# Four first blocks of H go through the first chunk of d together; the clock warm-up reads a constant of the framework

## The chip, the cores and the metric

The kernel runs on one core of a Trainium2 chip. The metric is the device time of one execution in microseconds. Its engines here are TensorE (matmuls; loading the stationary operand is shown apart, as PEld), VectorE (DVE in the rows), ScalarE (ACT), GpSimd (POOL) and SyncE (SP), which issues most transfers. ScalarE issues a few transfers too.

## The reference

x is 2 x 1024 x 256 and passes through a mixture of experts and then through a modulated 256 x 256 product:

```
shared = gelu(x @ sw1 + sb1) @ sw2 + sb2                     # d = 256 -> H = 1024 -> 256
for the 2 of 4 experts that the gate picks for each batch:
    y = gelu(x @ ew1[e] + eb1[e]) @ ew2[e] + eb2[e]          # masked for some segments
x = x + shared + sum of (gate weight * mask * y)
x = x + (normalized weight, scaled by the condition) applied to x seen as 256 x 1024
```

The gate needs means of x over three segments of the tokens, so its result is known only some way into the shared part. That is why the shared part comes first.

## The kernel before

**Tiles.** A step is one half of one batch's tokens (512 columns) with one pair of weights; there are 12 steps. The first four are the shared weights on the four halves (groups 0 to 3), the others two experts for each batch. H is cut into 8 blocks of 128, d into 2 chunks of 128 (`c`). A block of H is one PSUM bank (`hid0` to `hid3` in turn) of 128 x 512.

**Split operands.** Every operand is split into a high part (`_hi`, a cast) and a low part (`_lo`, the operand less its high part), and each product is three matmuls: hi x hi, hi x lo, lo x hi. A block of the first layer is 2 chunks x 3 = 6 matmuls, and a block of the second layer also 6, into two banks (`mlp`). ScalarE makes the high parts of weights and of most of x, VectorE the low parts and the first high part of x (L726).

**Order on TensorE.** For block n the first layer is issued, then the second layer of block n - 3 (`LAG = 3`). Between them ScalarE applies gelu to block n (L532) and VectorE splits the result into `h_hi` (L780) and `h_lo` (L782), which the second layer waits for (`h_ready`). Block n takes the bank of block n - 4. The first three blocks have orders of their own: `first_of_all` for block 0 and `first_low_last` for blocks 1 and 2, which put the matmuls that need a low part of the weights last. Ahead of them are 8 warm-up matmuls on a tile of ones (`warm`), each recorded as two; VectorE writes that tile at L747, and TensorE and ScalarE wait for it.

**Order of transfers.** SyncE issues x of group 0 chunk by chunk (L289), the second and third piece of the first weights (L292, `W1_CHUNKS`), the first piece of the second weights (L293), and then, each behind the landing of an earlier one, the rest (L298, L300). ScalarE issues the first piece of the first weights (block 0, both chunks of d, 128 KB, L444) and the small inputs (L445). A table load and a gelu on one column of `warm` follow (L447), then its casts.

**Tables.** What ScalarE and VectorE do behind the gelu or the split of each block is written in two tables `after`, by (step, block).

Of the kernel before, what the change touches and what calls it, by code (L numbers as in the profile page):

```python
# [75 lines left out]

W1_CHUNKS = [(0, 1), (1, 2), (2, 4), (4, 6), (6, 8)]
W2_CHUNKS = [(0, 2), (2, 4), (4, 6), (6, 8)]
CHUNK1_OF = [next(k for k, (a, z) in enumerate(W1_CHUNKS) if a <= j < z) for j in range(HC)]
CHUNK2_OF = [next(k for k, (a, z) in enumerate(W2_CHUNKS) if a <= j < z) for j in range(HC)]  # L80
# [17 lines left out]
def build(nc, xt, w1s, w1e, w2s, w2e, b1e, small, mod_it, mod_oi, cond_rep, squares, out):  # L98
    with ExitStack() as ctx:
        def sb(name, shape, dt=F32):  # L100
            return ctx.enter_context(nc.sbuf_tensor(name, shape, dt))

        def sem(name):
            return ctx.enter_context(nc.semaphore(name))
# [63 lines left out]
        norm = sb("norm", [P, B * DC])  # L168
        warm = sb("warm", [P, P])
        table_warm = sb("table_warm", [P, 1])  # L170
# [4 lines left out]
        x0_landed = [sem(f"x0_landed{c}") for c in range(DC)]  # L175
        x_landed = [None] + [sem(f"x_landed{g}") for g in range(1, GROUPS)]
        sw1_landed = [sem(f"sw1_landed{k}") for k in range(len(W1_CHUNKS))]
        sw2_landed = [sem(f"sw2_landed{k}") for k in range(2)]
# [7 lines left out]
        dve_step = sem("dve_step")  # L186
        warm_ready = sem("warm_ready")
# [3 lines left out]
        x_lo_ready = [sem(f"x_lo_ready{g}") for g in range(GROUPS)]  # L191
        sw1_hi_ready = [sem(f"sw1_hi_ready{k}") for k in range(len(W1_CHUNKS))]
        sw1_ready = [sem(f"sw1_ready{k}") for k in range(len(W1_CHUNKS))]
# [74 lines left out]
        def hid_bank(n):  # L268
            return hid[n % (HID_RING if n < HC * T_LAST else 2)]

        def last_cols(r):
            return slice(r * D, (r + 1) * D)
# [14 lines left out]
        def _(sp):  # L287
            for c in range(DC):
                sp.dma_start(acc[:, 0, c], xt[:, 0, c]).then_inc(x0_landed[c], 16)  # L289
            for k in (1, 2):  # L290
                a, z = W1_CHUNKS[k]
                sp.dma_start(w1_raw[:, a:z], w1s[:, a:z]).then_inc(sw1_landed[k], 16)  # L292
            sp.dma_start(w2_raw[:, 0:2], w2s[:, 0:2]).then_inc(sw2_landed[0], 16)  # L293

            for k in (3, 4):
                a, z = W1_CHUNKS[k]
# [13 lines left out]
            for n in range(1, LOADS):  # L310
                e = experts[n - 1]
                with nc.allow_non_contiguous_dma(reason="eight numbers for each partition"):
                    sp.dma_start(b1[:, n, :], b1e[bass.ds(e, 1)].rearrange("e p j -> p (e j)")).then_inc(b1_landed, 16)
                if n == 1:
                    for k in range(len(W1_CHUNKS)):
# [238 lines left out]
        def _(dve):  # L554
# [203 lines left out]
            after = {(0, 0): [(low_w2, 0)], (0, 1): [(low_w1, 3)], (0, 2): [(low_w2, 1)], (0, 3): [(low_w1, 4)],  # L758
                     (0, 4): [(low_w2, 2)], (0, 5): [(low_x, 1)], (0, 7): [(low_w2, 3)],
# [54 lines left out]
        def _(pe):  # L814
            def warm_up(count):
                for _ in range(count):
                    nc.tensor.matmul(hid[0][:, 0:P], warm[:], warm[:], start=True, stop=True)  # L817

# [49 lines left out]

            pe.wait_ge(warm_ready, 1)
            warm_up(WARM_UPS)  # L870


# [9 lines left out]
            def first(n, kind=None):  # L882
# [4 lines left out]
                if j == 0:  # L887
                    if grp > 0:
                        pe.wait_ge(x_hi_ready[grp], DC)
                    for ready in x0_hi_ready if grp == 0 else ():  # L890
                        pe.wait_ge(ready, 1)
# [15 lines left out]

            def first_of_all():
                to = hid_bank(0)[:]
                pe.wait_ge(sw1_hi_ready[0], 1)  # L910
                pe.wait_ge(x0_hi_ready[0], 1)
                nc.tensor.matmul(to, w1_hi[:, 0, 0, 0], x_hi[:, 0, 0], start=True, stop=False)  # L912
                pe.wait_ge(x_lo_ready[0], 1)
                nc.tensor.matmul(to, w1_hi[:, 0, 0, 0], x_lo[:, 0, 0], start=False, stop=False)  # L914
                pe.wait_ge(x0_hi_ready[1], 1)
                nc.tensor.matmul(to, w1_hi[:, 0, 0, 1], x_hi[:, 0, 1], start=False, stop=False)  # L916
                pe.wait_ge(sw1_ready[0], 1)
                for c in range(DC):
                    nc.tensor.matmul(to, w1_lo[:, 0, 0, c], x_hi[:, 0, c], start=False, stop=False)  # L919
                pe.wait_ge(x_lo_ready[0], DC)  # L920
                nc.tensor.matmul(to, w1_hi[:, 0, 0, 1], x_lo[:, 0, 1], start=False, stop=True).then_inc(hidden_ready, 1)  # L921


            def first_low_last(n):
                to = hid_bank(n)[:]
                pe.wait_ge(sw1_hi_ready[CHUNK1_OF[n]], 1)
                for c in range(DC):
                    nc.tensor.matmul(to, w1_hi[:, 0, n, c], x_hi[:, 0, c], start=(c == 0), stop=False)  # L928
                    nc.tensor.matmul(to, w1_hi[:, 0, n, c], x_lo[:, 0, c], start=False, stop=False)  # L929
                pe.wait_ge(sw1_ready[CHUNK1_OF[n]], 1)  # L930
                for c in range(DC):
                    last = nc.tensor.matmul(to, w1_lo[:, 0, n, c], x_hi[:, 0, c], start=False, stop=(c == DC - 1))  # L932
                last.then_inc(hidden_ready, 1)

# [46 lines left out]
            for n in range(HC * len(STEPS)):  # L981
# [84 lines left out]
```

## Time and profile before

| | us |
|---|---|
| time, median of 3 runs (lowest, highest) | 270.55 (270.48, 270.58) |
| time of the profiled execution | 270.89 |
| its span, from the first to the last instruction | 269.1 |
| TensorE busy in it | 265.2 |
| ScalarE, VectorE, GpSimd busy | 115.0, 190.6, 23.1 |

The span is what the profile covers; 1.79 us of the profiled execution's time lie around it. Matmuls are pipelined, so the record of a 128 x 512 matmul (0.39 us) is longer than the step from one to the next, and steps are read from the starts or ends of records that follow one another. In the chain of waits each piece counts only the time that it adds. A weight load is recorded apart and lies ahead of its matmul.

### The profile page before, as it was taken

How to read it: one execution, taken by the hardware profiler on the slowest of the kernel's cores; microseconds unless marked ns; L12 is line 12 of the kernel's file. 1: busy time of each engine (PE TensorE's matmuls, PEld its weight loads, DVE VectorE, ACT ScalarE, POOL GpSimd, SP SyncE). 2: the span in 40 equal slices, each digit the busy share in tenths (PEclk: the TensorE clock that was granted, in tenths of full speed). 3: DMA queues.
4: the chain of work that ended last, by engine and by line, in shares of the span. 5: the costliest groups of instructions: out<-in, count | busy, mean ns of one | idle time of the engine just before them, and what ended most of it. 6: DMA issues, size and time to landing. Idle time of an engine off the chain costs nothing.

```text
span 269.1 us, 3805 instructions
## 1 busy us (share of the span) xinstructions
PE 265.2 (99%) x1276; PEld 227.3 (84%) x1276; DVE 190.6 (71%) x406; ACT 115.0 (43%) x212; POOL 23.1 (9%) x60
## 2 busy tenths in 40 slices
PE   8999999999999999999999999999999999999995
PEld 7888888888888888888888888889999988888995
DVE  4788888666997379856468658558989576539365
ACT  4673232222565655354544422247524331276650
POOL 3400000488300000000100000000000000000000
PEclk9999999999999999999999999999999999999999
DMA  6870000006113401240000431300020400140404
GB/s 210 254 284 0 1 0 2 0 1 262 51 22 136 156 4 47 113 159 0 4 2 0 160 118 44 136 25 0 2 80 40 121 2 4 79 158 0 158 4 156
DMA packets 8384, 20.17 MB, mean 75 GB/s; under 512 B 1568, under 2 KB 4384, under 8 KB 7328
## 3 DMA queue, kind: packets, MB, share of 16 engines
q1 hardware_dynamic: 7920, 19.42, 20.5%
q8 instruction: 23, 0.38, 0.6%
q10 hardware_dynamic: 432, 0.30, 0.3%
q14 instruction: 9, 0.07, 0.1%
HBM read 15.52 MB, written 4.19 MB: 73 GB/s over the span
## 4 chain that ended last, share of the span: by engine, by line
PE 99%; DVE 0%; issue 0%
PE mlp L822 16%; PE mlp L821 16%; PE mlp L820 16%; PE hid L821 16%; PE hid L822 16%; PE hid L820 16%; PE hid L817 1%; PE hid L928 0%; PE hid L932 0%; PE hid L929 0%; PE hid L919 0%; PE hid L912 0%; PE hid L914 0%; DVE acc L809 0%; PE hid L916 0%; PE hid L921 0%
## 5 line engine op out<-in xcount | busy, mean ns | idle before, releaser
L532 ACT ACTIVATE gelu<-hid,b 128x512 f32<-128x512 f32 x64 | 44.1, 689 | 93.7 <-PE hid L822 93.6
L780 DVE CAST h_hi<-gelu 128x512 fp32r<-128x512 f32 x88 | 38.0, 432 | 54.2 <-ACT gelu L532 53.8
L821 PE MATMUL hid<-x_lo,w_hi 128*128 128x512 f32 (+1 forms) x186 | 70.3, 378 | 0.0
L820 PE MATMUL hid<-x_hi,w_hi 128*128 128x512 f32 (+1 forms) x186 | 70.3, 378 | 0.0
L822 PE MATMUL hid<-x_hi,w_lo 128*128 128x512 f32 (+1 forms) x186 | 70.3, 378 | 0.0
L822 PE MATMUL mlp<-h_hi,w_lo 128*128 128x512 f32 (+1 forms) x176 | 66.4, 377 | 0.0
L821 PE MATMUL mlp<-h_lo,w_hi 128*128 128x512 f32 (+1 forms) x176 | 66.4, 377 | 0.0
L820 PE MATMUL mlp<-h_hi,w_hi 128*128 128x512 f32 (+1 forms) x176 | 66.4, 377 | 0.0
L782 DVE TENSOR_TENSOR h_lo<-gelu,h_hi 128x512 fp32r<-128x512 f32 x88 | 64.2, 729 | 3.0
L820 PEld LDWEIGHTS hid<-x_hi,w_hi 128*128 128x128 f32 x186 | 34.9, 188 | 6.0
L822 PEld LDWEIGHTS hid<-x_hi,w_lo 128*128 128x128 f32 x186 | 34.9, 188 | 6.0
L821 PEld LDWEIGHTS hid<-x_lo,w_hi 128*128 128x128 f32 x186 | 34.9, 188 | 6.0
L532 ACT ACTIVATE gelu<-hid,sm 128x512 f32<-128x512 f32 x32 | 22.0, 688 | 41.4 <-PE hid L822 41.2
L821 PEld LDWEIGHTS mlp<-h_lo,w_hi 128*128 128x128 f32 x176 | 33.1, 188 | 5.7
L820 PEld LDWEIGHTS mlp<-h_hi,w_hi 128*128 128x128 f32 x176 | 33.0, 188 | 5.7
L822 PEld LDWEIGHTS mlp<-h_hi,w_lo 128*128 128x128 f32 x176 | 33.0, 188 | 5.6
L699 DVE SCALAR_TENSOR_TENSOR acc<-mlp,coef,acc 128x170 f32<-128x170 f32 (+2 forms) x58 | 15.9, 338 | 0.0
L742 DVE SCALAR_TENSOR_TENSOR h_lo<-gelu,coef,h_hi 128x170 fp32r<-128x170 f32 (+1 forms) x24 | 8.0, 390 | 10.1 <-ACT h_hi L506 10.1
L492 ACT ACTIVATE w_hi<-w_raw 128x512 fp32r<-128x512 f32 x16 | 10.0, 624 | 2.7 <-DMA w_raw<-in_w1e_dram 2.7
L733 DVE TENSOR_TENSOR w_lo<-w_raw,w_hi 128x512 fp32r<-128x512 f32 x16 | 10.9, 684 | 0.1
L480 ACT ACTIVATE acc<-acc,bias 128x170 f32<-128x170 f32 (+2 forms) x32 | 11.0, 392 | 0.0
L735 DVE TENSOR_TENSOR w_lo<-w_raw,w_hi 128x512 fp32r<-128x512 f32 x16 | 10.9, 684 | 0.0
(152 smaller groups left out, 207.3 us busy)
## 6 DMA issues: line engine op xcount, KB each, us to landing
w_raw<-in_w1e_dram SPq DMA_DIRECT2D x4, 1024.0 KB, 4.9
w_raw<-in_w2e_dram SPq DMA_DIRECT2D x4, 1024.0 KB, 4.8
squares_dram<-turned SPq DMA_DIRECT2D x4, 512.0 KB, 2.8
acc<-in_xt_dram SPq DMA_DIRECT2D x3, 512.0 KB, 7.5
rows<-squares_dram SPq DMA_DIRECT2D x12, 128.0 KB, 2.9
out_dram<-acc SPq DMA_DIRECT2D x6, 256.0 KB, 2.1
w_raw<-in_w1s_dram SPq DMA_DIRECT2D x3, 256.0 KB, 4.4
w_raw<-in_w2s_dram SPq DMA_DIRECT2D x1, 768.0 KB, 5.8
```

The costliest lines, as they stand in the source:

```text
L480: last = nc.scalar.activation(to, to, ACT.Identity, bias=bias[:, c, b, s:s + 1])
L492: last = nc.scalar.activation(w1_hi[:, u, q], w1_raw[:, q], ACT.Copy)
L532: nc.scalar.activation(gelu[:, n % G_RING], hid_bank(n)[:], ACT.Gelu_apprx_tanh, bias=by).then_inc(gelu_ready, 1)
L699: last = v.scalar_tensor_tensor(out=to, in0=of, scalar=coef[:, b, k:k + 1], in1=to, op0=ALU.mult, op1=ALU.add)
L733: v.tensor_tensor(w1_lo[:, u, q], w1_raw[:, q], w1_hi[:, u, q], ALU.subtract).then_inc(w1_ready, 1)
L735: v.tensor_tensor(w2_lo[:, u, q], w2_raw[:, q], w2_hi[:, u, q], ALU.subtract).then_inc(w2_ready, 1)
L742: last = v.scalar_tensor_tensor(out=of_block(h_lo[:, n % H_RING], i0, i1), in0=of_block(gelu[:, n % G_RING], i0, i1), scalar=coef[:, B - 1 ...
L780: v.tensor_copy(h_hi[:, n % H_RING], gelu[:, n % G_RING]).then_inc(h_hi_ready, 1)
L782: v.tensor_tensor(h_lo[:, n % H_RING], gelu[:, n % G_RING], h_hi[:, n % H_RING], ALU.subtract).then_inc(h_ready, 1)
L820: nc.tensor.matmul(to, s_hi, m_hi, start=first, stop=False)
L821: nc.tensor.matmul(to, s_hi, m_lo, start=False, stop=False)
L822: return nc.tensor.matmul(to, s_lo, m_hi, start=False, stop=final)
```

## The change

The first transfers of the first-layer weights are laid out anew: the first 256 KB hold chunk 0 of d for blocks 0 to 3, the next 256 KB chunk 1 for the same blocks, and blocks 4 to 7 follow as before in two pieces. ScalarE issues the first two. Each is cast and subtracted in two pairs of blocks. On TensorE the four blocks go through chunk 0 together (four hi x hi, four with x_lo, four with w_lo), then each block goes through chunk 1 by itself. The first cast of w2 stands ahead of gelu 0 instead of behind it. The warm-up matmuls and the first gelu read the framework's constant of ones (one column, read with a step of zero), which is written ahead of the kernel's body; the tile `warm`, its memset and its semaphore go.

```
-W1_CHUNKS = [(0, 1), (1, 2), (2, 4), (4, 6), (6, 8)]
+FRONT, FRONT_PAIR = 4, 2
+W1_CHUNKS = [(4, 6), (6, 8)]
...
+        def front_cols(c):
+            return slice(c * FRONT * P, (c + 1) * FRONT * P)
+        w1_flat = w1_raw[:].rearrange("p j c m -> p (j c m)")
+        def front_raw(c, pair):
+            blocks = w1_flat[:, front_cols(c)].rearrange("p (j m) -> p j m", m=P)
+            return blocks[:, pair * FRONT_PAIR:(pair + 1) * FRONT_PAIR]
+        def of_pair(tile, c, pair):
+            return tile[:, 0, pair * FRONT_PAIR:(pair + 1) * FRONT_PAIR, c]
...
         def _(sp):
-            for k in (1, 2):
-                sp.dma_start(w1_raw[:, a:z], w1s[:, a:z]).then_inc(sw1_landed[k], 16)
             sp.dma_start(w2_raw[:, 0:2], w2s[:, 0:2]).then_inc(sw2_landed[0], 16)
-            for k in (3, 4):
-                sp.wait_ge(sw1_landed[k - 2], 16)
-                sp.dma_start(w1_raw[:, a:z], w1s[:, a:z]).then_inc(sw1_landed[k], 16)
+            sp.wait_ge(front_landed[1], 16)
+            sp.dma_start(w1_flat[:, w1_chunk(0)], w1s[:, w1_chunk(0)]).then_inc(sw1_landed[0], 16)
             sp.wait_ge(sw2_landed[0], 16)
+            sp.dma_start(w1_flat[:, w1_chunk(1)], w1s[:, w1_chunk(1)]).then_inc(sw1_landed[1], 16)
...
         def _(act):
-            act.dma_start(w1_raw[:, 0:1], w1s[:, 0:1]).then_inc(sw1_landed[0], 16)
+            for c in range(DC):
+                act.dma_start(w1_flat[:, front_cols(c)], w1s[:, front_cols(c)]).then_inc(front_landed[c], 16)
             act.dma_start(sm[:], small).then_inc(small_landed, 16)
-            act.wait_ge(warm_ready, 1)
-            nc.scalar.activation(table_warm[:], warm[:, 0:1], ACT.Gelu_apprx_tanh)
+            nc.scalar.activation(table_warm[:], nc.const_aps.tensor(1.0, [P, 1], F32), ACT.Gelu_apprx_tanh)
+            def high_front(c):
+                act.wait_ge(front_landed[c], 16)
+                for pair in range(FRONT // FRONT_PAIR):
+                    nc.scalar.activation(of_pair(w1_hi, c, pair), front_raw(c, pair), ACT.Copy).then_inc(front_hi_ready[c], 1)
-            high_w1(0)
+            high_front(0)
             high_x0(1)
-            high_w1(1)
-            high_w1(2)
-            after = {(0, 0): [(high_w2, 0)], (0, 1): [(high_w1, 3)], (0, 2): [(high_w1, 4), (high_w2, 1)],
+            high_front(1)
+            high_w2(0)
+            after = {(0, 0): [(high_w1, 0)], (0, 2): [(high_w1, 1), (high_w2, 1)],
...
         def _(dve):
+            def low_front(c):
+                for pair in range(FRONT // FRONT_PAIR):
+                    dve.wait_ge(front_hi_ready[c], pair + 1)
+                    v.tensor_tensor(of_pair(w1_lo, c, pair), front_raw(c, pair), of_pair(w1_hi, c, pair),
+                                    ALU.subtract).then_inc(front_ready[c], 1)
-            v.memset(warm[:], 1.0).then_inc(warm_ready, 1)
-            low_w1(0)
+            low_front(0)
             low_x_chunk(0, 1)
-            low_w1(1)
-            low_w1(2)
+            low_front(1)
+            low_w2(0)
...
         def _(pe):
             def warm_up(count):
+                ones = nc.const_aps.tensor(1.0, [P, P], F32)
                 for _ in range(count):
-                    nc.tensor.matmul(hid[0][:, 0:P], warm[:], warm[:], start=True, stop=True)
+                    nc.tensor.matmul(hid[0][:, 0:P], ones, ones, start=True, stop=True)
...
-            pe.wait_ge(warm_ready, 1)
             warm_up(WARM_UPS)
...
+            def front_blocks():
+                for j in range(FRONT):
+                    pe.wait_ge(x0_hi_ready[0], 1)
+                    pe.wait_ge(front_hi_ready[0], j // FRONT_PAIR + 1)
+                    nc.tensor.matmul(hid_bank(j)[:], w1_hi[:, 0, j, 0], x_hi[:, 0, 0], start=True, stop=False)
...
-                if n == 0:
-                    first_of_all()
-                elif n < LAG:
-                    first_low_last(n)
+                if n < FRONT:
+                    if n == 0:
+                        front_blocks()
+                    if n >= LAG:
+                        both_chunks(n - LAG, None)
```

**The start of TensorE's stream.** TensorE before, from the first warm-up matmul to the start of block 1 (`hid1`); w1 is the first layer's weights:

```order
L817 MATMUL hid0<-warm 128x128 [waits warm_ready]
L817 MATMUL hid0<-warm 128x128 x7
L912 MATMUL hid0<-x_hi,w1_hi 128x512 [waits x0_hi_ready0,sw1_hi_ready0]
L914 MATMUL hid0<-x_lo,w1_hi 128x512 [waits x_lo_ready0]
L916 MATMUL hid0<-x_hi,w1_hi 128x512 [waits x0_hi_ready1]
L919 MATMUL hid0<-x_hi,w1_lo 128x512 [waits sw1_ready0]
L919 MATMUL hid0<-x_hi,w1_lo 128x512
L921 MATMUL hid0<-x_lo,w1_hi 128x512 [waits x_lo_ready0]
L928 MATMUL hid1<-x_hi,w1_hi 128x512 [waits sw1_hi_ready1]
L929 MATMUL hid1<-x_lo,w1_hi 128x512
```

After, from the warm-up to the middle of the matmuls with the low weights of chunk 0:

```order
L847 MATMUL hid0<-const-float32-1.0 128x128 x8
L940 MATMUL hid0<-x_hi,w1_hi 128x512 [waits front_hi_ready0,x0_hi_ready0]
L940 MATMUL hid1<-x_hi,w1_hi 128x512 [waits front_hi_ready0,x0_hi_ready0]
L940 MATMUL hid2<-x_hi,w1_hi 128x512 [waits front_hi_ready0,x0_hi_ready0]
L940 MATMUL hid3<-x_hi,w1_hi 128x512 [waits front_hi_ready0,x0_hi_ready0]
L943 MATMUL hid0<-x_lo,w1_hi 128x512 [waits x_lo_ready0]
L943 MATMUL hid1<-x_lo,w1_hi 128x512
L943 MATMUL hid2<-x_lo,w1_hi 128x512
L943 MATMUL hid3<-x_lo,w1_hi 128x512
L946 MATMUL hid0<-x_hi,w1_lo 128x512 [waits front_ready0]
L946 MATMUL hid1<-x_hi,w1_lo 128x512 [waits front_ready0]
```

The first matmul of block 1 stood behind the six of block 0; now it is the second of all, and numbers 1 to 3 of the stream ask only for x_hi and w1_hi of chunk 0.

**From block 0 to the second layer.** TensorE before, block 3 (the last of the first 24 matmuls) and the first matmul of the second layer; block 0 had ended 18 matmuls further up, at L921:

```order
L820 MATMUL hid3<-x_hi,w1_hi 128x512 [waits sw1_ready2]
L821 MATMUL hid3<-x_lo,w1_hi 128x512
L822 MATMUL hid3<-x_hi,w1_lo 128x512
L820 MATMUL hid3<-x_hi,w1_hi 128x512
L821 MATMUL hid3<-x_lo,w1_hi 128x512
L822 MATMUL hid3<-x_hi,w1_lo 128x512
L820 MATMUL mlp00<-h_hi,w2_hi 128x512 [waits h_ready,sw2_ready0]
```

After, from the matmul that ends block 0 to the first of the second layer; blocks 1 to 3 go through chunk 1 between them:

```order
L954 MATMUL hid0<-x_hi,w1_lo 128x512 [waits front_ready1]
L950 MATMUL hid1<-x_hi,w1_hi 128x512 [waits front_hi_ready1]
L952 MATMUL hid1<-x_lo,w1_hi 128x512 [waits x_lo_ready0]
L954 MATMUL hid1<-x_hi,w1_lo 128x512 [waits front_ready1]
L950 MATMUL hid2<-x_hi,w1_hi 128x512 [waits front_hi_ready1]
L952 MATMUL hid2<-x_lo,w1_hi 128x512 [waits x_lo_ready0]
L954 MATMUL hid2<-x_hi,w1_lo 128x512 [waits front_ready1]
L950 MATMUL hid3<-x_hi,w1_hi 128x512 [waits front_hi_ready1]
L952 MATMUL hid3<-x_lo,w1_hi 128x512 [waits x_lo_ready0]
L954 MATMUL hid3<-x_hi,w1_lo 128x512 [waits front_ready1]
L850 MATMUL mlp00<-h_hi,w2_hi 128x512 [waits h_ready,sw2_ready0]
```

The second layer of block 0 stands at the same place of the stream, but block 0 ends nine matmuls ahead of it instead of eighteen.

**SyncE's first transfers.** Before (w1s and w2s are the shared weights in memory, acc holds x):

```order
L289 DMA acc<-in_xt_dram 128x512 x2
L292 DMA w1_raw<-in_w1s_dram 128x256
L292 DMA w1_raw<-in_w1s_dram 128x512
L293 DMA w2_raw<-in_w2s_dram 128x512
L298 DMA w1_raw<-in_w1s_dram 128x512 [waits sw1_landed1]
L298 DMA w1_raw<-in_w1s_dram 128x512 [waits sw1_landed2]
L300 DMA w2_raw<-in_w2s_dram 128x1536 [waits sw2_landed0]
L302 DMA acc<-in_xt_dram 128x1024 x3
```

After:

```order
L310 DMA acc<-in_xt_dram 128x512 x2
L311 DMA w2_raw<-in_w2s_dram 128x512
L314 DMA w1_raw<-in_w1s_dram 128x512 [waits front_landed1]
L316 DMA w1_raw<-in_w1s_dram 128x512 [waits sw2_landed0]
L317 DMA w2_raw<-in_w2s_dram 128x1536
L319 DMA acc<-in_xt_dram 128x1024 x3
L320 DMA mod_raw<-in_mod_it_dram 128x512
```

The pieces of w1 for blocks 1 to 3 are gone from this queue, the one for blocks 4 and 5 waits for the second transfer of ScalarE's queue, and the one for blocks 6 and 7 for the first piece of w2.

## Rows read from the trace of the kernel before

**Rows 1.** The page: span and the chain that ended last.
```profile
span 269.1 us, 3805 instructions
...
PE 99%; DVE 0%; issue 0%
```

**Rows 2.** Waits of PEld: line waited for: us in total, times, longest.
```profile
PEld hid L817 <- DVE warm L747: 1.0, 1, 1.0
PEld hid L914 <- DVE x_lo L718: 0.3, 1, 0.3
```

**Rows 3.** The chain in order of time, 0 to 12 us: start, us, what.
```profile
1.05 3.78 PE hid L817 x16
4.83 0.59 PE hid L912
5.42 0.55 PE hid L914
5.97 0.43 PE hid L916
6.39 0.59 PE hid L919 x2
...
7.22 0.23 PE hid L928
...
9.95 0.23 PE hid L820
```

**Rows 4.** Tile x_hi: count, duration ns min/median/max, first and last start.
```profile
L919 PE MATMUL hid<-x_hi,w_lo x2: 400/482/564, 6.2 to 6.6; 128*128 128x512 f32 x2
```

**Rows 5.** The timeline, 0 to 8.3 us: start, us, engine, line, operation.
```profile
0.28 0.10 POOL L1051 MEMSET const-float32-1.0<- 128x1 f32 x1
...
0.83 0.17 DVE L747 MEMSET warm<- 128x128 f32 x1 [0.83 <-PEq L1051]
...
1.04 3.49 PEld L817 LDWEIGHTS hid<-warm 128*128 128x128 f32 x16 [1.04 <-DVE warm L747]
...
3.96 0.43 DVE L726 CAST x_hi<-acc 128x512 fp32r<-128x512 f32 x1 [2.93 <-DMA acc<-in_xt_dram]
4.15 0.42 ACT L461 ACTIVATE w_hi<-w_raw 128x256 fp32r<-128x256 f32 x1 [1.00 <-DMA w_raw<-in_w1s_dram]
4.42 0.69 DVE L718 TENSOR_TENSOR x_lo<-acc,x_hi 128x512 fp32r<-128x512 f32 x1
4.62 0.29 PEld L912 LDWEIGHTS hid<-x_hi,w_hi 128*128 128x128 f32 x1
...
5.17 0.29 PEld L914 LDWEIGHTS hid<-x_lo,w_hi 128*128 128x128 f32 x1 [0.26 <-DVE x_lo L718]
...
5.22 2.00 SPq L298 DMA_DIRECT2D w_raw<-in_w1s_dram  x2
...
6.90 0.63 ACT L461 ACTIVATE w_hi<-w_raw 128x512 fp32r<-128x512 f32 x1 [1.14 <-DMA w_raw<-in_w1s_dram]
...
7.55 0.33 SPq L300 DMA_DIRECT2D w_raw<-in_w2s_dram  x1
```

**Rows 6.** Stretches of 1 us: busy by engine, granted clock, DMA share, GB/s.
```profile
3.00:4.00 1.00, 1.00 (x7) 1.00 (x7) 0.04 (x1) 0.16 (x1) 0.00 (x0) 1.00 0.94 314
4.00:5.00 1.00, 1.00 (x5) 0.82 (x4) 0.96 (x2) 0.59 (x2) 0.00 (x0) 1.00 1.11 369
```

**Rows 7.** The timeline, 27 to 29.6 us, one block from end to split.
```profile
27.01 0.19 PEld L822 LDWEIGHTS hid<-x_hi,w_lo 128*128 128x128 f32 x1
27.24 0.39 PE L822 MATMUL hid<-x_hi,w_lo 128*128 128x512 f32 x1
...
27.66 0.69 ACT L532 ACTIVATE gelu<-hid,sm 128x512 f32<-128x512 f32 x1 [0.99 <-PE hid L822]
...
28.45 0.43 DVE L780 CAST h_hi<-gelu 128x512 fp32r<-128x512 f32 x1 [0.32 <-ACT gelu L532]
...
28.92 0.69 DVE L782 TENSOR_TENSOR h_lo<-gelu,h_hi 128x512 fp32r<-128x512 f32 x1
```

More of the change, by code:

```diff
@@ L74 @@
 LAG = 3
-W1_CHUNKS = [(0, 1), (1, 2), (2, 4), (4, 6), (6, 8)]
+FRONT, FRONT_PAIR = 4, 2
+W1_CHUNKS = [(4, 6), (6, 8)]
 W2_CHUNKS = [(0, 2), (2, 4), (4, 6), (6, 8)]
-CHUNK1_OF = [next(k for k, (a, z) in enumerate(W1_CHUNKS) if a <= j < z) for j in range(HC)]
+CHUNK1_OF = {j: k for k, (a, z) in enumerate(W1_CHUNKS) for j in range(a, z)}
 CHUNK2_OF = [next(k for k, (a, z) in enumerate(W2_CHUNKS) if a <= j < z) for j in range(HC)]
@@ L168, in build @@
         norm = sb("norm", [P, B * DC])
-        warm = sb("warm", [P, P])
         table_warm = sb("table_warm", [P, 1])
@@ L176, in build @@
         x_landed = [None] + [sem(f"x_landed{g}") for g in range(1, GROUPS)]
+        front_landed = [sem(f"front_landed{c}") for c in range(DC)]
         sw1_landed = [sem(f"sw1_landed{k}") for k in range(len(W1_CHUNKS))]
@@ L186, in build @@
         dve_step = sem("dve_step")
-        warm_ready = sem("warm_ready")
         consts_ready = sem("consts_ready")
@@ L191, in build @@
         x_lo_ready = [sem(f"x_lo_ready{g}") for g in range(GROUPS)]
+        front_hi_ready = [sem(f"front_hi_ready{c}") for c in range(DC)]
+        front_ready = [sem(f"front_ready{c}") for c in range(DC)]
         sw1_hi_ready = [sem(f"sw1_hi_ready{k}") for k in range(len(W1_CHUNKS))]
@@ L269, in hid_bank, with w1_chunk @@
             return hid[n % (HID_RING if n < HC * T_LAST else 2)]
+        def front_cols(c):
[6 more added lines that the diff above has]
+            return tile[:, 0, pair * FRONT_PAIR:(pair + 1) * FRONT_PAIR, c]
+        def w1_chunk(k):
+            a, z = W1_CHUNKS[k]
+            return slice(a * DC * P, z * DC * P)
         def last_cols(r):
@@ L289, in _ @@
                 sp.dma_start(acc[:, 0, c], xt[:, 0, c]).then_inc(x0_landed[c], 16)
-            for k in (1, 2):
-                a, z = W1_CHUNKS[k]
-                sp.dma_start(w1_raw[:, a:z], w1s[:, a:z]).then_inc(sw1_landed[k], 16)
             sp.dma_start(w2_raw[:, 0:2], w2s[:, 0:2]).then_inc(sw2_landed[0], 16)
-            for k in (3, 4):
-                a, z = W1_CHUNKS[k]
-                sp.wait_ge(sw1_landed[k - 2], 16)
-                sp.dma_start(w1_raw[:, a:z], w1s[:, a:z]).then_inc(sw1_landed[k], 16)
+            sp.wait_ge(front_landed[1], 16)
+            sp.dma_start(w1_flat[:, w1_chunk(0)], w1s[:, w1_chunk(0)]).then_inc(sw1_landed[0], 16)
             sp.wait_ge(sw2_landed[0], 16)
+            sp.dma_start(w1_flat[:, w1_chunk(1)], w1s[:, w1_chunk(1)]).then_inc(sw1_landed[1], 16)
             sp.dma_start(w2_raw[:, 2:8], w2s[:, 2:8]).then_inc(sw2_landed[1], 16)
@@ L314, in _ @@
                 if n == 1:
+                    for c in range(DC):
+                        sp.wait_ge(front_ready[c], FRONT // FRONT_PAIR)
                     for k in range(len(W1_CHUNKS)):
@@ L443, in _ @@
         def _(act):
-            act.dma_start(w1_raw[:, 0:1], w1s[:, 0:1]).then_inc(sw1_landed[0], 16)
+            for c in range(DC):
+                act.dma_start(w1_flat[:, front_cols(c)], w1s[:, front_cols(c)]).then_inc(front_landed[c], 16)
             act.dma_start(sm[:], small).then_inc(small_landed, 16)
-            act.wait_ge(warm_ready, 1)
-            nc.scalar.activation(table_warm[:], warm[:, 0:1], ACT.Gelu_apprx_tanh)
+            nc.scalar.activation(table_warm[:], nc.const_aps.tensor(1.0, [P, 1], F32), ACT.Gelu_apprx_tanh)
             def high_x0(c):
@@ L751, in _ @@
             low_x_chunk(0, 0)
-            low_w1(0)
+            low_front(0)
             low_x_chunk(0, 1)
-            low_w1(1)
-            low_w1(2)
+            low_front(1)
+            low_w2(0)
             dve.wait_ge(dve_step, 1)
-            after = {(0, 0): [(low_w2, 0)], (0, 1): [(low_w1, 3)], (0, 2): [(low_w2, 1)], (0, 3): [(low_w1, 4)],
+            after = {(0, 0): [(low_w1, 0)], (0, 2): [(low_w2, 1)], (0, 3): [(low_w1, 1)],
                      (0, 4): [(low_w2, 2)], (0, 5): [(low_x, 1)], (0, 7): [(low_w2, 3)],
@@ L889, in first @@
                         pe.wait_ge(x_hi_ready[grp], DC)
-                    for ready in x0_hi_ready if grp == 0 else ():
-                        pe.wait_ge(ready, 1)
                     pe.wait_ge(x_lo_ready[grp], DC)
@@ L905, in first @@
                 last.then_inc(hidden_ready, 1)
[L908 to L912, printed above, removed]
-                pe.wait_ge(x_lo_ready[0], 1)
-                nc.tensor.matmul(to, w1_hi[:, 0, 0, 0], x_lo[:, 0, 0], start=False, stop=False)
-                pe.wait_ge(x0_hi_ready[1], 1)
[L916 to L921, printed above, removed]
@@ L924, in first_low_last @@
[L924 to L933, printed above, removed]
+            def front_blocks():
[3 more added lines that the diff above has]
+                    nc.tensor.matmul(hid_bank(j)[:], w1_hi[:, 0, j, 0], x_hi[:, 0, 0], start=True, stop=False)
+                pe.wait_ge(x_lo_ready[0], 1)
+                for j in range(FRONT):
+                    nc.tensor.matmul(hid_bank(j)[:], w1_hi[:, 0, j, 0], x_lo[:, 0, 0], start=False, stop=False)
+                for j in range(FRONT):
+                    pe.wait_ge(front_ready[0], j // FRONT_PAIR + 1)
+                    nc.tensor.matmul(hid_bank(j)[:], w1_lo[:, 0, j, 0], x_hi[:, 0, 0], start=False, stop=False)
+                pe.wait_ge(x0_hi_ready[1], 1)
+                for j in range(FRONT):
+                    pe.wait_ge(front_hi_ready[1], j // FRONT_PAIR + 1)
+                    nc.tensor.matmul(hid_bank(j)[:], w1_hi[:, 0, j, 1], x_hi[:, 0, 1], start=False, stop=False)
+                    pe.wait_ge(x_lo_ready[0], DC)
+                    nc.tensor.matmul(hid_bank(j)[:], w1_hi[:, 0, j, 1], x_lo[:, 0, 1], start=False, stop=False)
+                    pe.wait_ge(front_ready[1], j // FRONT_PAIR + 1)
+                    nc.tensor.matmul(hid_bank(j)[:], w1_lo[:, 0, j, 1], x_hi[:, 0, 1], start=False,
+                                     stop=True).then_inc(hidden_ready, 1)
@@ L1040, in second_layer @@
         return w.reshape(-1, HC, P, D).transpose(0, 2, 1, 3)
+    shared = first_layer(ew["cond_sw1"])[0]
+    front = shared[:, :FRONT]
     mod = a["L1_cond_weight"][0, :, :, 0]
@@ L1044 @@
         "xt": a["x"].reshape(B, D, 2, RH, DC, P).transpose(5, 0, 2, 4, 3, 1).reshape(P, GROUPS, DC, HALF),
-        "w1s": first_layer(ew["cond_sw1"])[0], "w1e": first_layer(ew["cond_ew1"]),
+        "w1s": _np.concatenate([front.transpose(0, 2, 1, 3).reshape(P, -1), shared[:, FRONT:].reshape(P, -1)], axis=1),
+        "w1e": first_layer(ew["cond_ew1"]),
         "w2s": second_layer(ew["cond_sw2"])[0], "w2e": second_layer(ew["cond_ew2"]),
```

## Prediction, made before the changed kernel ran

> **What bounds the kernel now.** I read the page first. The span is 269.1 us, and the chain that ends last is 99% TensorE [rows 1]. So an edit counts only if it moves TensorE's stream. The waits of TensorE's weight loads over the whole span come next: there are two, 1.0 us for the memset of the warm-up tile and 0.3 us for the low half of x [rows 2]. The reader is to see that this is a short list: nothing later than 5.2 us holds them. The chain in order of time then shows the pace at the front [rows 3]. The matmuls of 128x512 end at 5.42, 5.97 and 6.39, two more by 6.99, and from there one each 0.23 us. A step of 0.42 us is 512 columns at 1.2 GHz, a step of 0.227 is the 2.4 GHz level (12 matmuls from 7.22 to 9.95). The granted clock reads 1.00 at both, so here only the steps tell the level [rows 6]. Between 6.39 and 6.75 the pace changes (the first of the two L919 matmuls starts at 6.19 and takes 0.564, so it ends 0.36 behind its forerunner; the second ends 0.24 later) [rows 3, 4], so the clock rises at about 6.67. From 1.04 to there the engine had work without a pause, but for 0.26 us ahead of the weight load at 5.17 [rows 5]. Only here is anything to be won: from the weight load of the first matmul at 4.62 to the end of the sixth at 7.22 there are 2.60 us [rows 3, 5], where the high level without a wait gives 0.58 (0.19 and 0.39 for a load and a matmul, [rows 7]) and five steps of 0.227, 1.71 us. The most that lies in the front is 0.9 us, 0.3% of the time, plus whatever lets the first matmul start ahead of 4.62.
>
> **The change part by part.** I number the real matmuls from 0; up to number 29 both kernels issue the same 30 (24 for four blocks of H, 6 of the second layer), so I compare the end of number 4 and then any wait behind it.
>
> *Warm-up.* The memset of 0.17 us and the wait for it go. VectorE's first work is at 0.83, which is the memset, and the constant is written at 0.28 [rows 5], so the warm-up starts at about 0.8 instead of 1.04. Its 16 records take 3.49 us of weight loads and end at about 4.3 instead of 4.53. That alone gives no time, since number 0 waits for data. A constant read with a step of zero is not in the trace: if its records cost 0.30 us each rather than 0.22, the burst would end at 5.5 and push number 0 back by 0.5 us; if they cost less, nothing is won. I take the same duration, as the tile that it replaces has the same shape.
>
> *First operands.* Before, number 0 needed 256 KB of x (cast at 3.96) and 128 KB of weights (cast at 4.15 on ScalarE, 0.42 us, weight load at 4.62) [rows 5]. Now the weights' first transfer is 256 KB beside the same 256 KB of x, and each cast of it is 128x256 again. The extra 128 KB at the 314 to 369 GB/s of that stretch [rows 6] is 0.36 to 0.42 us, if both queues share evenly; if the ScalarE queue's transfer is held by latency and not by bytes, it is 0. I take 0.39: x is cast at 4.35, weights at 4.54, and their cast ends at 4.95, so the weight load of number 0 stands at 5.0 (bounds 4.62 and 5.1). If the cast of a 128x2x128 view with a step cost as much as a 128x512 one (0.63 us, [rows 5]), 5.2; I keep 0.42.
>
> A rule of the Trainium skill speaks to this, in "DMA: Bandwidth & Descriptors", section "Issuing engines are not separate DMA queues": transfers issued by several engines run on the same 16 DMA engines and interleave, and a second issuing engine saves only its issue time. By it the end of the range with no delay falls away and the 0.39 us stand.
>
> *Order of the first 24.* Number 0 ends 0.80 us behind its weight load, as before (4.62 to 5.42): 5.80. Numbers 1 to 3 now need only x_hi and the two weight casts (second one done at 5.4), where before number 1 waited for x_lo until 5.17. So they follow without a gap: 6.22 and 6.65 at the slow step, and with the rise at 6.67 number 3 ends at 6.88, number 4 at 7.11. Before it was 6.99 [rows 3]. **Term 1: +0.12 us**. The later start is paid back by the two short waits that go, and by the low clock: what is lost ahead of 6.67 counts only 0.227/0.427 = 0.53 of itself. With number 0 at 4.62 the term is -0.10, at 5.2 it is +0.22. If the clock rises with the earlier warm-up (0.24 us sooner), take off 0.24 x 0.47 = 0.11; I leave that out, since no row shows what the rise hangs on.
>
> *Second chunk of d.* Number 12 is the first that needs it; its weight load would stand at 7.11 + 8 x 0.227 - 0.62 = 8.3. Before, about as many bytes as are needed now were in when ScalarE cast the third weight chunk at 6.90 [rows 5] (1024 KB now, 1061 KB then). From a landing at 6.9, two casts of 0.42 and the VectorE subtractions of 0.42 each give the low halves at about 7.8 and 8.2, wanted at 8.7 and 9.4. No wait, 0.9 us to spare. The transfer of blocks 4 and 5 leaves SyncE when this lands (5.9 to 6.9, before 5.22 [rows 5]); it must be cast and subtracted by 12.7. It has 3.5 us or more for landing and 1.3 for the two operations, which is enough at 5.9 and just enough at 6.9: 0 to 0.3 us, I take 0.
>
> *Distance from block 0 to its second layer.* This is the new wait. Before, block 0 was finished by number 5 and used by number 24. Now it is finished by number 14, and the use is number 24 again: ten steps, 2.27 us. The pipeline between them, from a stretch where it is undisturbed [rows 7]: last matmul of a block starts at 27.24, its gelu at 27.66, the cast at 28.45, the subtraction at 28.92 with 0.69 us, so 2.37 us to the end, and 0.06 more to the weight load that waits for it (x_lo ends at 5.11, the load of L914 is at 5.17, [rows 5]): 2.43. A weight load normally stands 0.23 ahead of its matmul (27.01 and 27.24), so without a wait it would stand at 2.27 - 0.23 = 2.04, and 0.04 of lateness is hidden. **Term 2: +0.35 us**, bounds 0.25 and 0.5. Behind this weight load the whole stream of TensorE is queued, and nothing later gives it back. ScalarE and VectorE are free by then: w2's first transfer, behind the same bytes as before, was in when SyncE went on at 7.55 [rows 5], its two operations end at about 8.3 and 9.0, and the gelu starts at 9.4. Later blocks have their old distance again plus this delay.
>
> Behind that, ScalarE and VectorE do the same work in nearly the old order, and TensorE's stream is unchanged. Sum: +0.12 + 0.35 = +0.47 us. Against the profiled execution that is a span of 269.57 and a time of 271.36 (270.89, of which 1.79 lies around the span); against the median of 270.55 it is **271.0 us**. A change below 0.2%, 0.54 us, can't be told from none here; the forecast lies just inside.
>
> **The rivals.**
>
> *The clock rises later.* Before, the warm-up ended into number 0 without a hole (4.53 to 4.62). Now the warm-up ends at 4.3 and number 0 comes at 5.0: 0.7 us without work, in the middle of the run of activity that preceded the rise. If the low level then lasts as long behind number 0 as it lasted behind the first warm-up record before (1.04 to 6.67), it lasts to 10.6. Numbers 0 to 11 then go at 0.427; number 14 ends at 11.23 against 9.26 before: +1.97, and with term 2 the time is 272.9. For it: the hole is twice as large as the two before taken together (0.26 and 0.09). Against: 0.26 us did no harm. This is the rival on the slow side, at one place and with one price; it decides if that hole puts the rise off. If it puts it off by less, the time lies between 271.0 and 272.9.
>
> *The clock is up before the data is there.* The warm-up begins earlier and the real work later, so the rise may fall between. Then number 0 ends at 5.58, number 4 at 6.49, which is -0.50; term 2 stays: -0.15, 270.4. For it: the start moves by 0.24 us towards the side that favours it. Against: 1.04 to 4.5 at the low level was not enough before, by 2.2 us.
>
> Here the Trainium skill, in "TensorE: Matmul & The Clock Gate", section "What's actually happening", says that the observation window runs free and isn't reset by the kernel's start. By this rule the rise is tied neither to the first warm-up nor to number 0, and both rivals stay open; no run so far shows it, and the three times within 0.1 us speak for a fixed phase.
>
> *Front hidden, second layer in time.* The weights land as early as before (4.62 for number 0), and the clock is up early too: number 4 ends at 6.11, -0.88, with term 2 -0.53: 270.0. This is the floor, as nothing can start before the data, so a gain of more than 0.2% needs everything to go well at once.
>
> *The supply falls behind.* The transfers of blocks 4 and 5 or of the second chunk come 0.5 us later than I have them: +0.3 on top of 0.47, 271.3.
>
> **How the numbers follow.** Forecast (clock at 6.67 as before) 0.48, later clock 0.24, early clock 0.18, supply behind 0.05, all in time 0.05. The forecast's own spread is 270.75 to 271.2 (the bounds of the first weight load, -0.22 and +0.1, and of term 2), about a quarter of it above 271.09. Slower by over 0.2%: 0.24 + 0.05 + 0.12 = 0.41. Faster by over 0.2%: 0.05 and a little of the early clock, 0.07. The rest, 0.52, is within. The range from 270.2 to 272.6 holds the forecast, the early clock and most of the late one.
>
> **What would show it.** Warm-up records from 0.8; the weight load of number 0 at 5.0, after a hole of 0.7 us; twelve matmuls of the first chunk with no wait; the step from 0.42 to 0.227 near 6.7; a wait of 0.35 us of the first second-layer weight load for h_lo at about 11.4, and none after it. Steps of 0.42 us beyond number 4 would be the late clock, a first step of 0.227 the early one. A front without a wait for h_lo, or a wait at block 4, would prove me wrong.

## The result: a time that falls into two clusters

| | us |
|---|---|
| before, median of 16 runs (lowest, highest) | 270.58 (270.36, 271.04) |
| changed, median of 16 runs (lowest, highest) | 271.93 (270.73, 273.33) |
| ratio, 95% interval | 1.0051 (1.0032 to 1.0069) |
| changed, the profiled execution and its span | 270.73, 268.9 |

The changed kernel is slower by about 0.5%, 1.4 us, but the median stands where no run stands. The 16 times are two groups of eight: 270.73 to 271.18 and 272.67 to 273.33. Two later sets of eight runs of the same kernel bring it to 32 runs: 19 in the lower group (median 270.84) and 13 in the upper (median 272.94, from 272.50). Where the median of a set falls depends on the share of each, so it is the shares and the two levels that have to be explained. The kernel before has no such upper group: the 35 runs of it that stood beside the first experiments lie from 270.40 to 271.23. One later run of it, at 397.99 us and a granted clock of 0.63, is a slow run and is left out of every figure.

The profiled execution is one of the lower group. Its timeline at the front, start and duration in us:

```profile
0.74 3.49 PEld L847 LDWEIGHTS hid<-const-float32-1.0 128*128 128x128 f32 x16 [0.74 <-issue]
...
4.35 0.43 DVE L756 CAST x_hi<-acc 128x512 fp32r<-128x512 f32 x1 [3.46 <-DMA acc<-in_xt_dram]
4.52 0.72 ACT L475 ACTIVATE w_hi<-w_raw 128x256 fp32r<-128x256 f32 x2 [0.88 <-DMA w_raw<-in_w1s_dram]
...
5.05 0.76 PEld L940 LDWEIGHTS hid<-x_hi,w_hi 128*128 128x128 f32 x4 [0.82 <-DVE x_hi L756]
...
5.86 0.33 SPq L314 DMA_DIRECT2D w_raw<-in_w1s_dram  x1
...
6.92 0.75 DVE L751 TENSOR_TENSOR w_lo<-w_raw,w_hi 128x256 fp32r<-128x256 f32 x2
```

These lines answer [rows 5]. The warm-up starts at 0.74 instead of 1.04, with the same 3.49 us for 16 loads, and ends at 4.23. x is cast at 4.35 (was 3.96), the weights at 4.52 (was 4.15), and the first real weight load stands at 5.05 (was 4.62), behind a hole of 0.82 us. The chain in order of time, for [rows 3]:

```profile
0.74 3.76 DMA w_raw<-in_w1s_dram
...
4.52 0.43 ACT w_hi L475
...
5.08 1.15 PE hid L940 x4
6.24 0.91 PE hid L943 x4
7.14 0.91 PE hid L946 x4
...
8.50 0.24 PE hid L954
8.74 0.02 issue
8.77 0.70 ACT gelu L556
...
9.56 0.44 DVE h_hi L809
...
10.03 0.74 DVE h_lo L811
10.77 0.14 issue
10.91 0.47 PE mlp L850
...
12.53 0.23 PE hid L850
```

The first four real matmuls take 1.15 us together, fill included, and the next four 0.91. That is 0.227 a step from the start: in this run the clock stands at its high level of 2.4 GHz before number 0, where the profile of before changed at 6.67. Then the chain leaves TensorE at 8.74, walks through gelu, cast and subtraction of block 0, and comes back at 10.91. TensorE works on blocks 1 to 3 meanwhile; the new wait is the last part of this path, by which it outlasts them. Number 30, the first behind the 30 that both kernels share, starts its piece at 12.53, in the profile of before at 12.66. So this run of the changed kernel is a little shorter than that run of before, 268.9 against 269.1 in span. The wait list of the weight loads, for [rows 2]:

```profile
PEld hid L940 <- DVE x_hi L756: 0.8, 1, 0.8
PEld hid L847 <- issue: 0.7, 1, 0.7
PEld mlp L850 <- issue: 0.5, 1, 0.5
```

L850 is the wait for h_lo. This list gives "issue" for it; the chain above names what it waited for. The 0.5 us holds the ordinary gap between two loads too.

### The profile page after: what moved, and what is told of

Read it like the earlier page. It is cut to its first block, busy times and chain, and to the rows that moved or that the text cites. A ratio compares the mean times of both kernels' runs of the same rounds, so it can differ in the third digit from the quotient of the medians.

```text
span 268.9 us, 3807 instructions
## 1 busy us (share of the span) xinstructions
PE 264.6 (98%) x1276; PEld 226.5 (84%) x1276; DVE 190.3 (71%) x406; ACT 114.8 (43%) x213; POOL 21.5 (8%) x60
## 4 chain that ended last, share of the span: by engine, by line
PE 96%; DMA 1%; DVE 1%; ACT 0%; issue 0%; DVEq 0%
PE mlp L850 16%; PE mlp L851 16%; PE mlp L852 16%; PE hid L851 16%; PE hid L850 16%; PE hid L852 16%; DMA w_raw<-in_w1s_dram 1%; PE hid L940 0%; PE hid L943 0%; PE hid L946 0%; DVE h_lo L811 0%; ACT gelu L556 0%; DVE acc L838 0%; DVE h_hi L809 0%; ACT w_hi L475 0%
## 5 line engine op out<-in xcount | busy, mean ns | idle before, releaser
L851 PE MATMUL hid<-x_lo,w_hi 128*128 128x512 f32 (+1 forms) x184 | 69.6, 378 | 0.0
L850 PE MATMUL hid<-x_hi,w_hi 128*128 128x512 f32 (+1 forms) x184 | 69.5, 378 | 0.0
L852 PE MATMUL hid<-x_hi,w_lo 128*128 128x512 f32 (+1 forms) x184 | 69.5, 378 | 0.0
L850 PE MATMUL mlp<-h_hi,w_hi 128*128 128x512 f32 (+1 forms) x176 | 66.5, 378 | 0.1
L850 PEld LDWEIGHTS hid<-x_hi,w_hi 128*128 128x128 f32 x184 | 34.6, 188 | 5.9
L850 PEld LDWEIGHTS mlp<-h_hi,w_hi 128*128 128x128 f32 x176 | 33.0, 188 | 6.2 <-issue 0.5
```

What stands on the lines that cost most here:

```text
L850: nc.tensor.matmul(to, s_hi, m_hi, start=first, stop=False)
L851: nc.tensor.matmul(to, s_hi, m_lo, start=False, stop=False)
L852: return nc.tensor.matmul(to, s_lo, m_hi, start=False, stop=final)
```

## The experiments

### What makes the upper group

Three theories: HOLE (the pause between warm-up and the first real matmul keeps the clock low for longer), ORDER (the four blocks or their data), CONSTANT (warm-up on the constant counts for less). The changed kernel with the hole filled:

```
-WARM_UPS = 8
+WARM_UPS = 10
```

> The changed kernel with 10 warm-up matmuls instead of 8, so that they last to about 5.1 us and end into the first real matmul. If the hole of 0.8 us behind the warm-up makes the late clock (theory HOLE), the upper cluster of times (272.7 to 273.3) is gone and all runs lie at 270.8 to 271.3. If the front's order or its data make the upper cluster (theory ORDER), it stays at about half of the runs, 273.0. If warm-up matmuls on the constant read with a step of zero count for less than those on a tile (theory CONSTANT), it stays too, perhaps in fewer runs.

Measured: median 270.97, all 11 runs from 270.87 to 271.52 (seven up to 271.03, four from 271.36), ratio to before 1.0014 (1.0005 to 1.0023). The upper group is gone. Weight loads of the profiled run:

```profile
0.74 4.34 PEld L847 LDWEIGHTS hid<-const-float32-1.0 128*128 128x128 f32 x20 [0.74 <-issue]
5.08 0.49 PEld L940 LDWEIGHTS hid<-x_hi,w_hi 128*128 128x128 f32 x2
```

The 20 loads end where the first real one begins. ORDER as the cause by itself falls, since order and data are unchanged. CONSTANT had left room for fewer such runs, so the warm-up on the constant was tried in the kernel before:

```
+                ones = nc.const_aps.tensor(1.0, [P, P], F32)
...
-                    nc.tensor.matmul(hid[0][:, 0:P], warm[:], warm[:], start=True, stop=True)
+                    nc.tensor.matmul(hid[0][:, 0:P], ones, ones, start=True, stop=True)
...
-            pe.wait_ge(warm_ready, 1)
```

> The kernel before with the warm-up on the constant alone (starts at 0.77 instead of 1.04, ends at 4.3, first real matmul at 4.62 as before). HOLE: a hole of 0.3 us, little more than before: one cluster near 270.5, at most a few runs at 272.4. ORDER: one cluster, 270.4 to 270.5. CONSTANT: two clusters, part of the runs near 272.4.

Measured: median 270.61, all 11 from 270.49 to 271.18, ratio 0.9998 (0.9989 to 1.0007). No upper group, with a hole of 0.35 us. The change of the warm-up alone does nothing to the time. The profiled run took 270.49, and in its chain numbers 3 and 4 end at 6.49 (6.99 in [rows 3]):

```profile
6.04 0.45 PE hid L915 x2
```

So the front with an early clock occurs in the order of before too, and that run is 0.40 us shorter than the profiled one of before. The reverse, the changed kernel with the tile:

```
+            v.memset(warm[:], 1.0).then_inc(warm_ready, 1)
...
-                    nc.tensor.matmul(hid[0][:, 0:P], ones, ones, start=True, stop=True)
+                    nc.tensor.matmul(hid[0][:, 0:P], warm[:], warm[:], start=True, stop=True)
...
+            pe.wait_ge(warm_ready, 1)
```

> The changed kernel with the warm-up on the tile of ones again (starts at 1.04, ends at 4.53; first real matmul still at 5.05). HOLE: a hole of 0.5 us instead of 0.8: two clusters remain or the upper one gets rarer, lower one at 271.0 to 271.3, upper near 273. ORDER: half of the runs near 273. CONSTANT: the upper cluster is gone, all runs near 271.0.

Measured: median 271.02, ratio 1.0012 (1.0003 to 1.0022). Seven runs lie at 270.82 to 271.04, four at 271.57 to 271.66, none near 273. The profiled run was one of the four. Its weight loads and a part of its chain:

```profile
1.04 3.49 PEld L850 LDWEIGHTS hid<-warm 128*128 128x128 f32 x16 [1.04 <-DVE warm L780]
5.16 0.50 PEld L944 LDWEIGHTS hid<-x_hi,w_hi 128*128 128x128 f32 x2 [0.63 <-DVE x_hi L759]
```

```profile
5.19 1.98 PE hid L944 x4
7.17 0.93 PE hid L947 x4
```

The first four matmuls at the low level, then the high one: the clock rose near 7. They take 1.98 us here and 1.15 in the changed kernel's profile, which is enough for the 0.7 us between the two parts. That the hole does this is not shown: e1, without a hole, has four of 11 runs 0.5 us up as well, and in [rows 3] the clock rose at 6.67 without one. Taken alone this run would fit CONSTANT as well as HOLE, as the hole has shrunk with the later start of the warm-up (0.63 us). The decision comes from the kernel before, its own tile and order, with a hole put in:

```
-WARM_UPS = 8
+WARM_UPS = 6
```

> The kernel before with 6 warm-up matmuls instead of 8: they end at about 3.66, and the first real matmul stays at 4.62, a hole of 0.96 us with nothing else changed. HOLE: two clusters appear in this kernel too, one near 270.5 and one about 2 us above, near 272.5. ORDER and CONSTANT: one cluster, 270.5 (at most 0.2 us more).

Measured: two groups. Five runs from 270.45 to 270.71, seven from 272.11 to 272.92 (median 272.69). Nothing but the number and the end of the warm-up matmuls has changed. Its profile is of the upper group; a weight load first, then the chain:

```profile
4.59 0.29 PEld L912 LDWEIGHTS hid<-x_hi,w_hi 128*128 128x128 f32 x1 [0.91 <-ACT w_hi L461]
```

```profile
4.59 0.80 PE hid L912
5.39 0.56 PE hid L914
5.95 0.43 PE hid L916
6.37 0.85 PE hid L919 x2
7.23 0.43 PE hid L921
7.65 0.43 PE hid L928
...
9.36 0.85 PE hid L932 x2
10.21 0.43 PE hid L928
10.64 0.26 PE hid L929
10.90 0.24 PE hid L928
```

The same matmuls as in [rows 3], at 0.43 us a step up to 10.6 instead of 6.7: some nine more at the low level, 0.2 us each, make 1.8 of the 2.0 us by which this run (272.88) lies above the profiled run of before (270.89). TensorE has no pause in that stretch and waits for no transfer. ORDER and CONSTANT had said one group here, and HOLE is what remains. Nor is it the smaller number of warm-up matmuls by itself: the changed kernel and e2 have the same eight from 0.74 on, and of the two only the one with 0.82 us behind them has an upper group.

### Where the rest of the difference lies

The lower group alone is still above before by 0.26 us (270.84 against 270.58). Two theories for the wait ahead of number 24: DISTANCE (block 0 ends only ten steps ahead) and SUPPLY (w2 or its casts late). A repeat of the changed kernel went with them:

> The changed kernel unchanged, for another profile. HOLE: if this profile falls in the upper cluster (time near 273), its matmuls of 128x512 step by 0.43 us up to about 10 us; if in the lower (near 271), only up to 6.7 us at the latest. Any other cause of the upper cluster, such as late transfers or a wait further down, would show steps of 0.227 at the front and an idle TensorE somewhere.

Measured: eight runs, six from 270.66 to 270.91 and two at 272.50 and 272.85. The profile fell in the lower group and shows the high level from number 0 again, so it says nothing of the upper one.

The kernel before and the changed one, each with

```
-WARM_UPS = 8
+WARM_UPS = 18
```

> The kernel before with 18 warm-up matmuls, so that clock and data are both there when the first real matmul starts (between 6.7 and 7.8 us). No wait and no slow step in the first 30 real matmuls: from the first weight load to the end of number 24 it takes 0.58 + 24 x 0.227 = 6.0 us. Time 271.8 to 272.9, in one cluster. It is the base for the same with the changed kernel.

> The changed kernel with 18 warm-up matmuls. Theory DISTANCE (block 0 ends only ten steps ahead of its second layer): the same 24 matmuls and a wait of about 0.35 us, 6.4 us from first load to the end of number 24, and a time 0.3 to 0.4 us above that of the kernel before with 18 warm-up matmuls. Theory SUPPLY (the wait at number 24 comes from a late cast or transfer of w2, not from the distance): with 2 us more time for the data the wait is gone and both times are equal.

Measured: 272.12 (271.96 to 273.32, 4 runs) and 272.18 (271.79 to 273.08, 5 runs). As a pair of times this missed: with so many warm-up matmuls at a pace that depends on when the clock rises, their end moves from run to run, and the first real matmul came at 8.24 in the one profile and at 6.84 in the other. Inside the two profiles the question is decided. Of before:

```profile
8.24 0.23 PE hid L912
...
13.73 0.23 PE mlp L820
```

Of the changed one:

```profile
6.84 0.93 PE hid L940 x4
...
12.09 0.23 PE hid L954
12.31 0.10 issue
12.41 0.47 PE mlp L850
12.88 0.23 PE mlp L851
```

From number 0 to the end of number 24 that is 13.96 - 8.24 = 5.72 us against 12.88 - 6.84 = 6.04: the wait costs 0.32 us, although the data had 1.8 us more time than in the changed kernel. SUPPLY falls. The next version also speaks against it, as its number 24 starts at 10.90 without a wait, when the changed kernel's starts at 10.91 behind one. With three blocks in the front and 10 warm-up matmuls:

```
-                for j in range(FRONT):            # four loops of front_blocks
+                for j in range(FRONT - 1):
...
+                        fourth_block()
                         both_chunks(n - LAG, None)
```

`fourth_block` issues the six matmuls of block 3, both chunks.

> The changed kernel with 10 warm-up matmuls and with three blocks in the front instead of four: block 3 goes through both chunks behind them, so that block 0 ends 13 steps ahead of its second layer. DISTANCE: the wait at number 24 is gone, and the time falls by 0.3 to 0.4 us against 270.97 of the same with four blocks, to 270.6, equal to the kernel before. SUPPLY: the wait stays, 271.0. Steps of the second chunk come 0.7 us earlier and may wait 0.1 us for the low weights.

Measured: 270.60 (270.40 to 271.11, 11 runs), 0.37 under the same with four blocks, ratio to before 0.9996 (0.9987 to 1.0005). The wait is gone from its chain:

```profile
10.68 0.23 PE hid L852
10.90 0.23 PE mlp L850
11.13 0.23 PE mlp L851
```

Its weight loads at the start show something else:

```profile
0.74 3.79 PEld L847 LDWEIGHTS hid<-const-float32-1.0 128*128 128x128 f32 x20 [0.74 <-issue]
```

These are the same 20 loads from 0.74 as in e1, where they take 4.34 us. Here the clock rose while they ran, so the gap behind them is 0.59 us, and no run is in an upper group.

### Versions meant to win, and the hole once more

The kernel before, constant and 9 matmuls (`WARM_UPS = 9`):

> The kernel before with the warm-up on the constant and 9 matmuls, so that TensorE has work from 0.77 to the first real matmul at 4.7 without a hole. HOLE says only that a hole is to be avoided, so one cluster. If a start 0.27 us sooner lets the clock rise sooner by as much, 0.1 us under the kernel before: 270.5. If it rises at the same times, equal, 270.6.

Measured: 270.65 (270.51 to 271.14), ratio 1.0000 (0.9991 to 1.0009). Work without a hole from 0.74 on wins nothing over a start at 1.04.

Three blocks in the front, but 8 warm-up matmuls:

> The changed kernel with three blocks in the front and its 8 warm-up matmuls, so with the hole of 0.8 us. HOLE: two clusters as in the changed kernel, a part of the runs about 2 us above the others, the lower one near 270.5 since the wait of 0.35 us at number 24 is gone. If the four-block order had a part in the upper cluster, it is gone here: all near 270.5.

Measured: six runs from 270.37 to 270.61, six from 272.24 to 272.81, as HOLE had it; the upper group does not need the order with four blocks. The profile is of the upper group, and it has the changed kernel's own start (first real load at 5.12, hole 0.90):

```profile
5.15 1.62 PE hid L940 x3
6.77 1.28 PE hid L943 x3
8.05 1.19 PE hid L946 x3
9.24 0.24 PE hid L950
```

Nine matmuls at about 0.43, and the high level from 9.1. This is the nearest that the traces come to the changed kernel's upper group; a last repeat of that kernel was to catch it itself:

> The changed kernel unchanged, once more for a profile. HOLE: in a run near 273 the first twelve or so matmuls step by 0.43 us, up to about 10.6 us, and in a run near 270.8 only up to 6.7 us at the latest. A late transfer would instead leave TensorE idle.

Measured: five runs from 270.72 to 271.11, three from 272.70 to 272.87, and a profile of the lower group again. So a slow front of the changed kernel was never recorded, and its cause there rests on the same levels, on the hole being the only thing that e1 takes away, and on the two traces of e4 and e10.

Last, three blocks, 9 warm-up matmuls, and chunk 0 of the weights in two transfers:

```
-            for c in range(DC):
-                act.dma_start(w1_flat[:, front_cols(c)], w1s[:, front_cols(c)]).then_inc(front_landed[c], 16)
+            for q in range(FRONT // FRONT_PAIR):
+                half = slice(q * FRONT_PAIR * P, (q + 1) * FRONT_PAIR * P)
+                act.dma_start(w1_flat[:, half], w1s[:, half]).then_inc(pair_landed[q], 16)
+            act.dma_start(w1_flat[:, front_cols(1)], w1s[:, front_cols(1)]).then_inc(front_landed[1], 16)
```

> A version meant to beat both: three blocks in the front, chunk 0 of the weights in two transfers of 128 KB instead of one of 256, and 9 warm-up matmuls on the constant. If the 0.4 us later start of the first real matmul comes from the extra 128 KB that its transfer holds, its weight load moves from 5.05 back to 4.7, and the time is 0.2 to 0.4 us under that of three blocks with 10 warm-up matmuls (270.6): 270.2 to 270.4. If a third transfer's issue or the latency holds it, it stays at 5.0 with a hole of 0.3 us, 270.6.

Measured: 271.00 (270.72 to 271.25), ratio 1.0009 (1.0001 to 1.0018), a miss. Its timeline:

```profile
4.31 0.42 ACT L481 ACTIVATE w_hi<-w_raw 128x256 fp32r<-128x256 f32 x1 [0.18 <-DMA w_raw<-in_w1s_dram]
...
4.84 0.30 PEld L946 LDWEIGHTS hid<-x_hi,w_hi 128*128 128x128 f32 x2 [0.19 <-issue]
...
5.48 0.42 ACT L481 ACTIVATE w_hi<-w_raw 128x256 fp32r<-128x256 f32 x1 [0.76 <-DMA w_raw<-in_w1s_dram]
...
6.01 0.19 PEld L946 LDWEIGHTS hid<-x_hi,w_hi 128*128 128x128 f32 x1 [0.87 <-issue]
```

The first half came 0.2 us sooner than the whole had, the second half 1 us later, so the third matmul waited for its weights instead. No version beat the kernel before.

## Why the prediction was right or wrong

**The likeliest case was the wrong one.** The step that failed is the choice of a clock at 6.67 as before. The front with that rise (term 1, +0.12, time 271.0) is in no profile of the changed kernel. What happened is the two cases beside it, taken in turns: the early clock in all three profiles of the changed kernel, the late one by the times. That the range held the median is partly luck. It ended at 272.6, and all eight upper runs of the first set lie above that; the median came inside because half of the runs were in the other group. 0.41 stood for slower, but the forecast itself was a change within 0.2%, and the measured one is 0.5%.

**The early clock.** Number 4 was to end at 6.49 and ends at 6.46 (6.24 and one step). The profiled run was to be 0.15 us shorter than the profiled run of before and is 0.16 shorter (270.73 against 270.89). Yet its 270.4 was too low, as the lower group has its median at 270.84. Here the failing step is taking before's profile as typical of before: it lies 0.3 us above the median, so the gain of 0.50 ahead of number 4 was reckoned against a rise that a typical run of before need not have. The profile of e2 bears this out: with the clock up early the old order ends number 4 at 6.49, where the changed kernel does at 6.46. Against the medians the lower group is slower by 0.26.

**The late clock.** 272.9 was worked out, and the median of the 13 upper runs is 272.94. The closeness is partly luck: the sum adds terms read against the profiled execution (270.89) to the median of 270.55, the same slip as above, and the upper runs spread from 272.50 to 273.33. Of the two profiled upper runs of other versions, the rise came at 10.6 in e4, as reckoned, and at 9.1 in e10. The point from which it decides was named, the hole behind the warm-up; e1 and e4 show it in both directions, though no upper run of the changed kernel itself was profiled. The size of the hole was 0.82 instead of 0.7, since the warm-up began at 0.74. Only its chance, 0.24, was low for what came in 13 of 32 runs, and the three times of before within 0.1 us were read as a fixed phase.

The same program opening does not fix the place of the rise: the same 20 warm-up loads from 0.74 on took 4.34 us in the profile of e1 and 3.79 in that of e8, and the kernel before spread over 0.8 us in 35 runs. The Trainium skill says in "TensorE: Matmul & The Clock Gate", section "What's actually happening", that the observation window runs free of the kernel's start. These runs agree with it. The prediction had given the three close times more weight than this rule.

**First operands.** x at 4.35 and weights at 4.54 were forecast, 4.35 and 4.52 came; the load at 5.0 came at 5.05. The 128 KB more on ScalarE's queue put off the data of both queues, x on SyncE's by 0.39 us and the weights by 0.37. The Trainium skill says in "DMA: Bandwidth & Descriptors", section "Issuing engines are not separate DMA queues", that transfers of several issuing engines run on the same DMA engines and interleave. The trace agrees. A cast of the stepped 128x2x128 view costs no more than a packed one: one alone takes 0.42 us in e12, as before.

**Second chunk, blocks 4 and 5.** No wait, as forecast. The second transfer was in by 5.86, at the early end of 5.9 to 6.9, and the low halves start at 6.92 where 7.8 was the end of the first in the late case.

**Distance from block 0 to its second layer.** Term 2 was +0.35 with bounds 0.25 and 0.5. Measured three ways: 0.32 inside the profiles of e6 and e7, 0.37 from e1 to e8, and in the repeat's chain (e5) number 24 ends at 11.40 where 0.23 behind number 23 would be 11.06, 0.34.

**In numbers.** The lower group is 0.26 us above before. The wait is worth 0.35, so about -0.1 is left for the rest of the front; this is a remainder and no run measures it (the profiles of e2 and of the changed kernel give -0.03 up to number 4). The upper group lies a further 2.1 us up, put down to the low clock by e4 and e10, and 13 of 32 of that is 0.85 on the average of all runs. The mean falls from 271.72 in the 32 runs to 271.12 in e1, by 0.6, since e1 has four slower runs of its own. By this account the larger part of the loss comes from the hole and not from the distance. The shares themselves are rough, 8 of 16, 2 of 8 and 3 of 8 runs.

## What to carry to other kernels

When the first real matmul is moved back, move the end of the warm-up with it: two more warm-up matmuls removed the upper group here and took 0.6 us off the mean (271.72 of 32 runs, 271.12 of e1's 11), and the wait that the reordering brought in cost 0.35. In a software pipeline, count the steps from the end of a block to its use before and after a reordering, and compare them with the latency between. Here, with the wait, the end of block 0 (8.74) and the end of number 24 (11.38) lie 2.64 us apart, 11.6 steps: ten steps were too few, and the thirteen of e8 enough. A median that falls between two groups of runs is no time of the kernel; list the runs, and profile more than one.

## What the runs showed of the hardware

The granted clock reads 1.00 in every stretch of 1 us from 4 to 11 in the changed kernel's run and in that of e4; only the steps (0.427 and 0.227 us for 512 columns) tell the two levels apart. Holes, as the profiled run of each version has them, and outcomes: 0 to 0.35 us, no run in an upper group (35 of before, 11 each of e1, e2 and e9); 0.63 (e3), none near 273, four of 11 runs 0.7 us up; 0.82 to 0.91, 26 of 56 runs about 2 us up. Two pauses with the clock already at its high level, 0.59 us in e8 and 0.87 us behind two real matmuls in e12, left no run of 11 in an upper group. Without a long hole the rise still came at different places: within the warm-up in e8, before number 0 in the changed kernel, at 6.67 in before, near 7 in e6. With the hole of 0.91 the steps stayed at 0.43 until 10.6 in one run, with 0.90 until 9.1 in another. Whether the changed kernel's upper runs rise at one such place or at several stays open, as none was profiled.
